# A graph network's node stage with its steps in a new order, and a lane's load of x further ahead of its use

**Profile.** The page is one execution under the profiler, slowest core; times in us unless marked ns, Lnnn a source line. Parts: engine busy times, 40 slices in busy tenths (PEclk is TensorE's granted clock), DMA queues, the critical chain, the costliest instruction groups (busy, mean ns, idle before and its releaser), DMA issues. The chain is left out here.

```text
span 12565.9 us, 239341 instructions
## 1 busy us (share of the span) xinstructions
PE 9604.8 (76%) x58771; PEld 8632.2 (69%) x58771; DVE 8166.7 (65%) x40535; ACT 4467.0 (36%) x16207; POOL 5987.3 (48%) x8005
## 2 busy tenths in 40 slices
PE   6777777777777777788868877788868788875998
PEld 5666666666666666677757776677757777765888
DVE  4555555555555555677756666566658888877777
ACT  3555555555555555322212221222212222221222
POOL 2333333333333333577756665666654444442444
PEclk8888878888888777899977787777778888888999
DMA  2222222222222222222211111211111111111111
GB/s 61 79 77 77 79 79 77 79 78 77 80 78 78 77 78 77 56 55 55 54 41 43 43 44 38 44 43 43 42 36 39 39 39 40 39 40 40 54 54 48
DMA packets 919772, 722.88 MB, mean 58 GB/s; under 512 B 453930, under 2 KB 871439, under 8 KB 919329
## 3 DMA queue, kind: packets, MB, share of 16 engines
q1 hardware_dynamic: 721696, 522.17, 14.8%
q0 software_dynamic: 197632, 196.80, 6.5%
HBM read 363.73 MB, written 360.00 MB: 58 GB/s over the span
## 5 line engine op out<-in xcount | busy, mean ns | idle before, releaser
L127 PE MATMUL bank<-ident 128*128 128x128 f32 x10000 | 1592.0, 313 | 97.2 <-PEq L883 59.3
L127 PEld LDWEIGHTS bank<-ident 128*128 128x128 f32 x10000 | 1539.6, 229 | 160.2 <-issue 60.0
L749 ACT ACTIVATE nodes_x<-nodes_z 125x161 f32<-125x161 f32 x2400 | 1006.5, 422 | 1515.6 <-DVE nodes_z L673 1515.4
L795 PE MATMUL bank<-ident,nodes_z 125*65 125x125 f32 x1600 | 496.6, 328 | 1216.2 <-DVE nodes_z L673 1215.9
L1147 POOL DMA_INDIRECT edge_rows<-table,edge_ends_now x832 | 1030.7, 1239 | 395.4 <-POOL edge_ends_now L1140 203.1
L795 PEld LDWEIGHTS bank<-ident,nodes_z 125*65 125x65 f32 x1600 | 262.0, 164 | 1294.4 <-issue 1293.9
L673 DVE SCALAR_TENSOR_TENSOR nodes_z<-bank,nodes_z 125x162 f32<-125x162 f32 x2400 | 812.3, 380 | 475.5 <-PE bank L814 451.0
L814 PE MATMUL bank<-self_v,nodes_v_t 128*125 128x98 f32 x4800 | 1079.0, 310 | 0.0
L663 DVE TENSOR_REDUCE nodes_sum<-nodes_z 125x2 f32<-125x322 f32 x400 | 195.2, 488 | 1298.6 <-DMA nodes_z<-rows 1298.3
L1190 POOL DMA_INDIRECT table<-edge_new,edge_into_now x600 | 742.0, 1237 | 486.0 <-issue 442.4
L812 PE MATMUL bank<-self_s,nodes_s_t 128*125 128x65 f32 x4800 | 931.2, 280 | 15.9 <-DVE ffn_y L233 13.7
(11 more groups left out here) (495 smaller groups left out, 31982.5 us busy)
## 6 DMA issues: line engine op xcount, KB each, us to landing
table<-nodes_z SPq DMA_DIRECT2D x1200, 160.2 KB
nodes_z<-rows SPq DMA_DIRECT2D x400, 160.2 KB
out<-nodes_res SPq DMA_DIRECT2D x400, 156.2 KB
nodes_v_t<-x_t SPq DMA_DIRECT2D x400, 94.7 KB
edge_dst_row<-dst SPq DMA_DIRECT2D x300, 122.1 KB
dest_rows<-kept SPq DMA_DIRECT2D x100, 316.4 KB
nodes_s_t<-x_t SPq DMA_DIRECT2D x400, 63.5 KB
kept<-att_keep SPq DMA_DIRECT2D x100, 218.8 KB
```

The lines of the kernel that those rows point to most:

```text
L127: pe.matmul(banks[2 * ((n + lead) % LANES) + odd][:, 0:128], w["ident"][:, :], w["ident"][:, :], start=True, stop=True)
L749: ins = act.activation(x3[:, k, :], z[:, l + 1, k, 0:X], ACT.Square, bias=z[:, l + 1, k, MEAN:MEAN + 1], scale=-1.0, accum_out=total[:, l, ...
L795: pe.transpose(banks[n % 2][0:S + 1, j * P:(j + 1) * P], z[:, l, k, 0:VS], ident)
```

**Old kernel.**

| | before |
|---|---|
| median of 3 runs | 12570.89 us (12570.47 to 12591.11) |
| profiled execution, and its span | 12567.56 us, span 12565.9 us |
| PE (matmul) busy over the span | 9604.8 us, 76% |
| DVE (VectorE) busy | 8166.7 us, 65% |
| POOL (GpSimd) busy | 5987.3 us, 48% |
| ACT (ScalarE) busy | 4467.0 us, 36% |
| mean granted TensorE clock | 0.838 |

**Task.**

```python
sc_s = xs @ Wsc0 * (a / np.sqrt(64))[:, None]
sc_v = jnp.einsum('nuc,uw->nwc', xv, Wsc1) * (a / np.sqrt(32))[:, None, None]
...
x = _layernorm(x + _L0_gnn_ref(x, ...), axis=-1)    # likewise L1, L2
...
# L3, after the attention over the edges
s2, v2 = _eq_ln(x, ln2_w0, ln2_b0, ln2_w1)
fs, fv = _eq_lin(s2, v2, f1_ws, f1_bs, f1_wv)
sc = jax.nn.silu(fs[:, :128])
fv = fv * jax.nn.sigmoid(fs[:, 128:])[:, :, None]
os_, ov = _eq_lin(sc, fv, f2_ws, f2_bs, f2_wv)
return x + _merge(os_, ov)                          # and a last _layernorm
```

**Patch.** The list of positions of the node stage is replaced, and `part` goes from 8.60 to 8.40. No step is added or taken away, and the bodies of the steps are the same. In the new list a lane's `sum0` stands at 10.65 behind its `load` (4.15 before), and `mult0` at 13.01 (11.11 before).

```diff
-    part = 8.60
-    order = [("load", 0.0), ("sum0", 4.15), ("mean0", 4.72), ("mult0", 11.11), ("add0", 13.19), ("var0", 14.04),
-             ("turn1", 14.66), ("widen0", 15.29), ("copy1", 15.43), ("store1", 15.56), ("mult1", 18.14),
-             ("add1", 19.32), ("var1", 20.17), ("turn2", 20.66), ("copy2", 21.43), ("widen1", 22.52),
-             ("store2", 22.79), ("mult2", 25.8), ("add2", 26.98), ("var2", 33.28), ("widen2", 34.53),
-             ("store3", 34.8), ("root3", 34.8), ("offset3", 36.3), ("divide", 36.57), ("shift", 37.87),
-             ("double", 39.37), ("measure", 39.87), ("merge", 40.64), ("square", 41.24), ("widen", 41.57),
-             ("roots", 41.82), ("root_attr", 43.27), ("normalize", 43.54), ("scale", 43.54), ("ffn_turn", 44.91),
-             ("ffn_copy", 47.83), ("hidden", 49.54), ("activate", 51.64), ("gates", 54.47), ("ffn_out", 55.77),
-             ("residual", 58.89), ("out_measure", 59.74), ("out_merge", 63.84), ("out_widen", 64.21),
-             ("out_roots", 66.16), ("offset_out", 67.26), ("finish", 70.46), ("store_out", 71.54)]
+    part = 8.40
+    order = [("load", 0.0), ("sum0", 10.65), ("mean0", 11.22), ("mult0", 13.01), ("add0", 14.19), ("var0", 15.04),
+             ("turn1", 16.17), ("widen0", 16.29), ("store1", 16.6), ("copy1", 16.94), ("mult1", 19.82),
+             ("add1", 21.0), ("var1", 21.85), ("turn2", 22.3), ("widen1", 23.3), ("store2", 23.57),
+             ("copy2", 24.42), ("mult2", 27.3), ("add2", 28.48), ("var2", 34.38), ("widen2", 35.71),
+             ("store3", 35.98), ("root3", 36.68), ("offset3", 37.63), ("divide", 37.9), ("shift", 39.2),
+             ("double", 39.85), ("measure", 40.25), ("merge", 41.02), ("square", 41.63), ("widen", 41.96),
+             ("roots", 42.28), ("root_attr", 43.53), ("scale", 43.8), ("normalize", 44.7), ("ffn_turn", 46.14),
+             ("ffn_copy", 48.01), ("hidden", 50.4), ("activate", 52.9), ("gates", 55.33), ("ffn_out", 56.65),
+             ("residual", 58.87), ("out_measure", 59.72), ("out_merge", 60.47), ("out_widen", 66.09),
+             ("out_roots", 66.34), ("offset_out", 67.99), ("finish", 70.39), ("store_out", 71.47)]
```

**Estimate beforehand.** The prediction took a 12.28 us loop through the load to bound the node stage; with TensorE's 8.95 us as the new step, 3.33 us x 400 = 1332 us is saved: about 11240 us, range 11020 to 11540.

**Effect.** Run time went down by 3.7%.

| | before | after |
|---|---|---|
| median of 3 runs | 12570.89 us | 12111.80 us (12107.91 to 12113.46) |
| ratio to before, 95% interval | | 0.9629 (0.9607 to 0.9651) |
| span of the profiled execution | 12565.9 us | 12106.2 us |
| lane steps from 1000 to 3000 us | 159 (12.58 us each) | 174 (11.49 us each) |

The kernel is 459 us faster. 400 steps at 1.09 us less make 436 us of it, so the gain lies in the steps of the node stage.

A forecast was written before the change was run, and what follows sets the result against it.

The forecast's parts named there:

- a loop through the load bounds the old order: Node stage: a loop through the load sets the 12.28 us step, sum to load 4.45 us, load to next sum 7.83.
- the same loop then spans two steps, 7.0 us each, and no longer binds: Node stage, new order: another lane's sum stands between load and sum, so the loop takes about 7.0 us a step.
- no engine fills the period, and TensorE at 8.95 us sets the new step: Node stage: TensorE, the busiest, works 8.95 of 12.28 us; that becomes the step, saving 3.33 us x 400.
- TensorE's gaps close, which should help its clock: Node stage: a transpose takes 0.44 us after a gap, 0.27 later; the gain pays for hand-offs and the round's turn.
- The way to the other side: Node stage: TensorE, still with gaps, stays at its lower clock, about 14.5 us a step, near 13450 us; chance slower 0.03.

**Why the prediction missed.**

The forecast was 11240 us, a gain of 1332 us; measured were 12111.80 us, a gain of 459 us.

**The main cause of the measured time.** In the node stage one DMA engine was all but full before the change and is quite full after it. Each lane step loads 65 rows and 97 rows of the transposed x and z (125 rows), and stores 125 rows into each of three tables and the result. Per step the one engine carries the whole 97-row load (97 packets), a fifth of each of the five transfers of 125 rows (25 packets each), and 5 packets of the 65-row load. The trace does not name the engines; the split goes by the DMA share (0.33, about five engines, where transfers of 125 rows run, and 0.07, one engine) and by the 19 landings recorded for the three loads of a lane, 13 + 1 + 5. By the rates in the trace (about 23 packets of 1000 B, 17.5 of 1312 B, 18 of 1280 B in a microsecond on one engine) that is an estimated 102 / 23 + 100 / 17.5 + 25 / 18 = 11.5 us. The step before took 12.58 us, after 11.49 us. There was about 1.1 us per step to be had, and the change took it: 459 us. Two runs of the new order with less on that engine show it. With only the 97-row load cut into 96 and 1 rows, at the same bytes, the kernel took 10911.28 us. With only the store of the result cut into 112 and 13 rows, 17 packets less on the engine, it took 11785.84 us.

The Trainium skill, "DMA: Bandwidth & Descriptors", section "Why a DMA increments its semaphore by 16 and not by 1", says that a DMA issued by SyncE runs on the largest number of engines up to 16 that divides the outermost dimension of both its sides, and on the lowest-numbered ones. By that rule 125 rows go over 5 engines, 65 over 13, 97 over one, 96 over 16. The traces agree in number: for the loads of one lane the kernel after records 19 landings, 13 + 1 + 5, and 35 with the 97-row load cut, 13 + 16 + 1 + 5 (without the three marks that stand at ends of issues). The DMA share is 0.58 where the 96-row load shares the time with 125-row transfers. Which engines they are the trace does not show.

**That a loop through the load bounds the old order.** Right. Moving the load alone ahead in the old list, all else as it was, gave 12106.20 us, the whole gain. It was not the whole truth: of the 7.83 us from the issue of z to the sum, about 97 / 23 = 4.2 us were the 97-row load's packets one after another, and with that load cut into 96 and 1 rows the old order took 11455.99 us. The numbers were read from one pair of sums, 12.28 us apart; the mean is 12.58 us, with 9.17 us of TensorE's work in it instead of 8.95 us, and 141 of 159 sums waited for the load, not every one. That shifts the forecast by some 30 us and is not why it missed.

**That the same loop then spans two steps, 7.0 us each, and no longer binds.** This is the step that failed. Halving the loop over two lanes takes the 7.83 us for latency, of which two lanes can have theirs at once. Most of it was occupancy of one engine, which every lane needs in turn: 4.2 us for the 97-row load and 1.4 us for the fifth of z behind it. A load issued earlier only queued for longer: 12.06 us from the issue of z to its sum after the change. The sum kept 411.9 us of its 504.9 us of waiting per 2000 us.

**That no engine fills the period, and TensorE at 8.95 us sets the new step.** This went by the busy times of the five compute engines; in the same row the DMA share is 0.25, a mean over 16 engines. One of the 16 was busy for 11.5 of 12.58 us by the sum above, and that term was left out. It, not TensorE, set the step: 11.49 us. The full change and the moved load alone end at the same step with granted clocks of 0.81 and 0.87, so TensorE was not the limit in either. Only in the new order with the 97-row load cut did TensorE come near it, with 7.73 of 8.47 us.

**That TensorE's gaps close, which should help its clock.** Not here: after the change TensorE still stood for 345.9 us in 152 waits behind the held-up sum (2.3 us each), and the granted clock was 0.82, against 0.81 before (1000 to 3000 us). With the 97-row load cut in the new order most of the gaps did close: the clock rose to 0.93, the work fell to 7.73 us per step, below the 8.95 us that were taken, and the step was 8.47 us. Then the gain forecast, 1332 us, was more than reached: 1655 us against the 12566.39 us of the kernel before in those runs.

**The way to the other side**, TensorE at its lower clock for good, did not occur.

**What to carry to other kernels.**

A DMA share is a mean over 16 engines: look at its level in stretches of a microsecond, where 0.07 is one engine alone, and add up the packets that one engine gets per step before you call the DMA idle. A transfer issued earlier hides latency, not occupancy; if the issuing engine loses all its waits and one issue becomes several microseconds long, look for something full behind it. Where one engine is full, try to cut a row count that keeps to few engines into one that spreads and a rest: 97 into 96 and 1 gained 1200 us here, 125 into 112 and 13 gained 326 us.

**What the runs showed of the hardware.**

An issue can hold SyncE for 4.9 us (median of 175 in the kernel after; 0.7 us before) with one DMA engine full; with the 97-row load ahead of it cut into 96 and 1 rows the same issue took 0.26 us. Cutting the 156 KB store of the result into two DMAs cost less in issuing than it gave in packets, 0.82 us per step in all. Where one DMA engine alone moved 1312-byte packets, the rate was 22 to 25 GB/s; the same queue reached 167 GB/s in a microsecond in which the 96-row load ran.
